# A repeated row of edge destinations loaded as low bytes instead of 32-bit integers

### What is the reference?

```python
edge_index = jnp.stack([src, dst])                 # 53125 edges, sorted by dst
# third layer, h = layernorm(x):
m_in = jnp.concatenate([h[src], h[dst], edge_attr], axis=1)
m    = relu(m_in @ eW1 + eb1) @ eW2 + eb2          # eW1: (256 + 256 + 64) x 512
agg  = segment_sum(m, dst, num_segments=3125)
```

### Which lines change?

The destinations come to the device as one byte each, the low byte of the number, beside the full integers that other stages keep. The repeated row of an item is then 64 x 512 bytes (32 KB in place of 128 KB). The table takes the low byte of the node number too, with three more VectorE operations of 64 x 104, so that the compare is of low bytes on both sides. It reads unsigned bytes in place of int32 and writes f32 as before.

```diff
-f32, i32, u32 = mybir.dt.float32, mybir.dt.int32, mybir.dt.uint32
+f32, i32, u32, u8 = mybir.dt.float32, mybir.dt.int32, mybir.dt.uint32, mybir.dt.uint8
...
+        node_low = SCR[0:WIN, 10084:10084 + CHUNK].bitcast(i32)
...
                 st(nc.vector.tensor_copy(base_wide, BANKS[5][:, 0:CHUNK]))
-                nc.vector.tensor_scalar(node_items[:], BANKS[5][0:WIN, 0:CHUNK], part[0:WIN, 0:1], None, ALU.add)
+                st(nc.vector.tensor_scalar(node_items[:], BANKS[5][0:WIN, 0:CHUNK], part[0:WIN, 0:1], None, ALU.add))
                 st.wait()
                 if not weights:
+                    st(nc.vector.tensor_copy(node_low, node_items[:]))
+                    st.wait()
+                    st(nc.vector.tensor_scalar(node_low, node_low, 255, None, ALU.bitwise_and))
+                    st.wait()
+                    nc.vector.tensor_copy(node_items[:], node_low)
                     st(nc.vector.tensor_copy(in_block_i, base_wide))
...
-        f_dst = XTRA[0:WIN, 0:UN * GE].bitcast(i32).rearrange("p (k n) -> p k n", n=GE)
+        f_dst = XTRA[0:WIN, 0:UN * GE // 4].bitcast(u8).rearrange("p (k n) -> p k n", n=GE)
...
-                    sp.dma_start(f_dst[:, slot, :], io["dst_row"][ds(group * GE, GE)].partition_broadcast(WIN)).then_inc(f_in[slot], 16)
+                    sp.dma_start(f_dst[:, slot, :], io["dst_low"][ds(group * GE, GE)].partition_broadcast(WIN)).then_inc(f_in[slot], 16)
...
-        "dst_row": dst,
+        "dst_low": np.ascontiguousarray(dst).view(np.uint8)[::4],
```

### What does the profiler show before the change?

How to read it: one execution, slowest core, us unless ns; L and a number is a source line. 1 busy time by engine, 2 the same in 40 slices (tenths; PEclk the granted TensorE clock), 3 DMA queues, 4 the chain that set the end, 5 groups by cost and what they waited for, 6 DMA issues and landing times. The chain is left out here.

```text
span 2267.1 us, 28803 instructions
## 1 busy us (share of the span) xinstructions
PE 1909.5 (84%) x5862; PEld 964.2 (43%) x5863; DVE 1087.7 (48%) x2302; ACT 674.6 (30%) x1153; POOL 1082.6 (48%) x1159
## 2 busy tenths in 40 slices
PE   1889889998846999695999999999969996699940
PEld 1333333333534666343333333333335565466630
DVE  6222222222440000393788888888834765344423
ACT  1333433333431222241333333333312211122210
POOL 1777777777431000351676777777611424111126
PEclk9855665555667999897999999999989998799975
DMA  4333333333336999295999999999975441121114
GB/s 132 103 100 102 103 101 102 102 101 102 121 131 232 400 403 365 85 355 201 255 263 252 265 267 262 265 260 261 252 189 147 144 124 54 56 66 63 63 54 142
DMA packets 180016, 399.20 MB, mean 176 GB/s; under 512 B 30730, under 2 KB 75380, under 8 KB 179564
## 3 DMA queue, kind: packets, MB, share of 16 engines
q0 software_dynamic: 64288, 194.84, 29.9%
q1 hardware_dynamic: 115308, 202.99, 27.9%
q10 hardware_dynamic: 351, 0.64, 0.1%
HBM read 267.35 MB, written 104.78 MB: 164 GB/s over the span
## 5 line engine op out<-in xcount | busy, mean ns | idle before, releaser
L519 PE MATMUL banks<-SCR 128*128 128x257 f32 x832 | 481.2, 685 | 61.4 <-ACT SCR L484 48.7
L1119 POOL DMA_INDIRECT SCR<-src_proj,src_items x416 | 405.1, 974 | 208.2 <-issue 88.5
L473 POOL DMA_INDIRECT SCR<-h_rows,src_items x416 | 409.5, 984 | 173.0 <-ACT SCR L484 70.4
L1200 PE MATMUL banks<-SCR 128*128 128x512 f32 x832 | 387.7, 609 | 16.0 <-DVE SCR L1164 14.3
L519 PEld LDWEIGHTS banks<-SCR 128*128 128x128 f32 x832 | 198.8, 297 | 343.4 <-ACT SCR L484 343.4
L1149 ACT ACTIVATE SCR<-SCR 128x1024 f32<-128x1024 f32 x208 | 219.9, 1057 | 365.7 <-DVE SCR L1177 365.7
L484 ACT ACTIVATE SCR<-SCR,w_items 128x256 f32<-128x256 f32 x416 | 211.6, 509 | 329.1 <-DMA SCR<-h_rows,src_items 326.7
L1177 DVE TENSOR_TENSOR SCR<-SCR,banks 128x1024 f32<-128x1024 f32 x208 | 253.6, 1219 | 19.9 <-DMA SCR<-src_proj,src_items 10.4
L509 DVE TENSOR_TENSOR BIG<-BIG,banks 64x257 f32 x208 | 87.6, 421 | 363.9 <-PE banks L519 360.7
L1200 PEld LDWEIGHTS banks<-SCR 128*128 128x128 f32 x832 | 150.3, 191 | 251.0 <-issue 179.3
L1211 PE MATMUL banks<-SCR,zeros 128*64 128x512 f32 x832 | 201.4, 605 | 0.0
(11 more groups left out here) (278 smaller groups left out, 2100.9 us busy)
## 6 DMA issues: line engine op xcount, KB each, us to landing
expert_in<-zeros SPq DMA_DIRECT2D x61, 512.0 KB, 11.0
expert_out<-zeros SPq DMA_DIRECT2D x53, 512.0 KB, 14.8
BIG<-in_L_ffn_w SPq DMA_DIRECT2D x16, 1024.0 KB, 9.3
SCR<-in_attr_t SPq DMA_DIRECT2D x104, 128.0 KB, 4.1
XTRA<-in_dst_row SPq DMA_DIRECT2D x104, 128.0 KB, 4.8
SCR<-dst_proj SPq DMA_DIRECT2D x104, 128.0 KB, 5.6
BIG<-zeros SPq DMA_DIRECT2D x25, 512.0 KB, 4.1
XTRA<-BIG SPq DMA_DIRECT2D x92, 128.0 KB, 4.6
```

Of the source, the lines that this page charges most:

```text
L473: nc.gpsimd.indirect_dma_start(out=rows0[:, n % R0, :], out_offset=None, in_=H0, in_offset=bass.IndirectOffsetOnAxis(ap=src_items[:, n:n + ...
L519: mm = nc.tensor.matmul(BANKS[slot][:, 0:257], S0[:, slot, t * P:(t + 1) * P], msg0[:, (slot * TPG + t) % NMSG, :], start=t == 0, stop=t = ...
L1119: nc.gpsimd.indirect_dma_start(out=f_rows[:, n % R1, :], out_offset=None, in_=PROJ, in_offset=bass.IndirectOffsetOnAxis(ap=src_items[:, n: ...
L1200: mm = nc.tensor.matmul(BANKS[t], f_cat[:, slot, t * P:(t + 1) * P], f_rhs[:, slot, :], start=True, stop=True)
```

### How long did it take before?

| | |
|---|---|
| time, median of 3 | 2273.22 us (2265.74 to 2275.48) |
| profiled execution: time, span | 2268.78 us, 2267.1 us |
| busy share of the span: PE, VectorE, GpSimd, ScalarE | 84%, 48%, 48%, 30% |
| second message sum | about 1064 to 1640 us of the span |
| load of the repeated destinations (L1137) | 104 times 128 KB, 4.8 us median to landing |
| compare (L1164), 64 x 512, int32 in, f32 out | 104 times, 477 ns median |
| conversions and the bitwise AND of 128 x 104 in the table of this sum (L379, L382, L385) | 0.20, 0.21 and 0.21 us, starting at 1058.01, 1058.37 and 1058.75 us |

### Faster or slower?

New time over old: 0.9975, so close to no change.

The changed kernel took 2266.88 us (median of 9; 2265.34 to 2269.91), the kernel before 2273.22 us beside it. The ratio is 0.9975 with a 95% interval of 0.9965 to 0.9985: 5.7 us less, between 3.4 and 8.0. Timed a second time, it was 0.9980 (0.9971 to 0.9989). That is a small gain, a quarter of a per cent, and clear of noise. The profiled executions happened to be equal (2268.78 us before, 2268.92 us after): the first is shorter than seven of the nine times of before, the second is the second longest of the nine after. So the two traces are compared stage by stage and not by their ends.

What follows compares the result with a forecast made beforehand. The prediction took TensorE's matmuls, 5.50 us an item, to bound the steady part of the second message sum. Steady part and table gave nothing, the start at most 1.5 us: sum 0 to -2 us, so 2271 us, range 2262 to 2280.

Steps and rivals of the forecast that it cites:

- The steady part gives nothing: Second message sum: TensorE's matmuls set 5.50 us per item without a gap, so 7% less traffic gives nothing there.
- close to a second limit: DMA engines in the steady part: share 0.99 at 264 GB/s, nearly limiting, but not what PE waits for.
- The start: Start of the second message sum: first compare waits 11.18 us for loads; 0.38 MB less saves at most 1.5 us.
- The table's new steps are free: Three operations added to the table cost about 1.1 us, inside 1.67 us in which VectorE waits for PE: nothing.
- The byte compare costs the same: VectorE's compare took 0.47 us; even twice as slow with bytes, 0.80 us of idle time would take it.
- The rival that would have ended slower: Byte compare over three times as long, 1.9 us: 0.6 us on each of 104 items, 2335 us; chance 0.03.
- The idle time of 0.80 us: VectorE was said to idle 0.80 us before each flush, enough to take a compare twice as slow.
- near-full DMA engines hide waits in the 5.50 us: Steady part: PE's 5.50 us per item hides waits for near-saturated DMA, so the kernel ends faster; chance 0.07.

### Why was the prediction right in its range and its direction, and too small in its size?

**The cause.** The change makes the kernel 4.5 to 5.7 us faster in two timings (ratios 0.9980 and 0.9975) because loads at the start of the second message sum land sooner, and the sum starts sooner. With small loads (32 KB in place of 128 KB) for the first 8 of 104 items alone the kernel gained 4.1 us (1.8 to 6.6); with small loads for all but those 8 it gained nothing (ratio 0.9999, 0.9988 to 1.0009); with the byte compare and the old traffic it gained nothing (1.0001, 0.9991 to 1.0012). The forecast was 2271 us in a range of 2262 to 2280, no change by half a per cent, with a sum of 0 to -2 us; 2266.88 us was measured.

**The steady part gives nothing: right.** The forecast read PE as the limit from 5.50 us an item without a gap and took the DMA share of 0.99 as close to a second limit, but not one. The period stayed 5.50 us while the share fell from 0.98 to 0.83. Only the remark "close to a second limit" was too cautious: with twice the old bytes in this load (256 KB), at 284 GB/s, the median rose by 1.1 us (-0.9 to +3.4). In the one trace of before, the stretch from the first to the last window sums was 561.42 us, 0.59 us longer than after, and PE's one wait in it, for an add, was 0.3 us; 14.6 us of waits of VectorE for DMA led to no more than this. With the old bytes put back beside the byte compare it was 560.83 us, as after the change.

**The start: right place, wrong chain, too small.** The start is counted here from the first matmul of the table of items to the first window sum, the first group of matmuls that adds up messages by node. The forecast named VectorE's first compare, which waited 11.18 us for its loads, and priced the start at 1.5 us at most, the bytes saved over 264 GB/s. The first compare did come sooner after the table, but only by 0.82 us (20.86 to 20.04 us). What sets the end of the start is the third compare: in VectorE's program the first add stands behind it, and in both traces that add started 0.41 us after the third compare did. The third compare came 1.80 us sooner, and the first window sum came 1.80 us sooner. In five of the eight traces the first window sum began 5.29 or 5.30 us after the third compare. In two it was 6.99 and 7.00 us, with a slow group of products between; in the second trace of the changed kernel it was 5.62 us, as PE was still busy with its first group. This start is the term that was mis-sized: 1.80 us by the trace against 1.5 us at most, and more by the timing. The rate in it was that of the steady part; in the trace of before the DMA engines moved 183 GB/s from 1062 to 1074 us, while the first compare waited, and 244 and 246 GB/s in the 8 us after that.

**What the trace doesn't hold.** Start and steady part together are 2.39 us in the two traces, and the timing says 3.4 to 8.0 us. A part of the difference is in how the start varies. Three traces of kernels with the old 128 KB loads at the start had 32.70, 33.18 and 35.21 us, two with loads of 256 KB had 34.68 and 35.18 us, and the three with small loads had 30.87, 30.90 and 31.35 us. The means for the old and the small loads are 33.7 and 31.0 us, 2.7 us apart, which lies within the intervals of the kernel with 8 small loads and of the second timing and below that of the first. In two of the five with old or larger loads the granted clock was at 1.00 while PE waited for the first add and fell to 0.50 about as the second group of products began, which then took 5.40 us in place of 3.70; in none of the three with small loads was there such a group. The Trainium skill, "TensorE: Matmul & The Clock Gate", Part 1, section "What's actually happening", states that the number of matmuls that run at the low clock when a kernel starts differs between runs of the same kernel. The traces agree for the start of this sum: in two traces of the changed kernel the same 16 matmuls took 8.79 us (5.09 and 3.70) and 10.17 us. That the low clock comes more often after larger loads is argued from eight traces and not shown.

The rest of the kernel varies by as much as the gain. From the first matmul of the stage behind this sum to the end of the span it was 602.6, 606.1 and 606.2 us in the traces with small loads at the start, and 604.2 to 605.7 us in the five others. The lead of 1.9 us that the changed kernel had at that first matmul (1660.99 against 1662.89 us) was gone at the end of that stage, at equal spans. So one trace can't show a gain of this size at its end, and where the part of the gain beyond the start comes from stays open.

**The table's new steps are free: right.** They took idle time of VectorE ahead of the add that follows the table's matmuls (L391, later L397), which went from 1.67 to 0.74 us; the estimate was 1.1 us of work, and 0.93 us of idle time went. That add started 7.22 us after the table's first matmul before and after.

**The byte compare costs the same: right.** The rival that would have ended slower needed a compare of 1.9 us. It took 474 ns in the median with bytes and 477 ns with int32. The Trainium skill, "VectorE: DVE Perf Modes", section "What auto-detection actually checks", states that a two-port mode is taken where a single source and the destination lie in SBUF, with a condition on their outer dimensions, and that 16-bit elements are asked for by the other faster modes. The trace agrees, the time of 512 elements didn't change with the width. The idle time of 0.80 us that was to take a slower compare doesn't stand before each flush (the add of a window to the accumulator), as the forecast had it: from 1100 to 1600 us there are 91 items, and VectorE waited for PE ahead of 65 flushes, 51.1 us in all. Nothing hung on this, as the compare didn't get slower.

**Rivals.** That near-full DMA engines hide waits in the 5.50 us fell: from the first to the last window sums it was 560.83 us with small loads, and 560.83 us with loads of the old size.

### What carries over to other kernels?

Where a pipelined loop is bound by one engine without a gap, a smaller load pays at the fill of the pipeline, not in its steady part; look for what the in-order engine must do ahead of the first step that feeds the bound engine, and time that. The price of the fill isn't the bytes over the bandwidth alone: when the bound engine is TensorE and waits there, its granted clock may fall back and add more, as in two of eight traces here, where it added 1.70 us. A gain of a quarter of a per cent is read from many timed runs: the spans of one trace each were equal here. To find the place of a small gain, put the old cost back in a part of the iterations and keep everything else.

### What did the runs show of the hardware beyond what was expected?

- The DMA share of the profile was no measure of what room was left. At a share of 0.98 the engines moved 263 GB/s, at 1.04 they moved 284 GB/s, and 7% fewer bytes took it from 0.98 to 0.83.
- The loads of the sum landed later when large ones were in flight: the median from issue to landing of the `dst_proj` rows in the steady part was 7.2 us with a row of 256 KB beside them, 5.5 us with 128 KB and 4.2 us with 32 KB. In that stretch PE waited for an add 5 times with 256 KB (2.2 us in all), once with 128 KB (0.3 us) and never with 32 KB.
- Waits of PE of 2.27 and 2.33 us between two groups of matmuls were each followed by a group of 5.40 us in place of 3.70, the first with a granted clock of 0.57 in the window of 4 us that holds it; after a wait of 2.55 us in the kernel with 256 KB loads in all items, the group took 3.70 us at 1.00.
